# Reordering item 0's weighings and biases and one down group where half 1 enters the second experts

## The chip, the cores and the metric

The kernel runs on the eight cores of one Trainium2 chip. Each core computes one of the eight batch rows (256 tokens of 128 channels) with no exchange between cores. The metric is the device time of a run, in microseconds, which is the time of its slowest core. Float32 is used throughout.

## The reference, cut to what matters

Two transformer layers run one after the other: attention 0 (16 heads, with a learned position term), a mixture of 8 experts, attention 1, and a second mixture of experts of four layers. The change lies in the last part, which per layer computes:

```python
logits = einsum('bsh,he->bse', x, rw) + rb
probs = softmax(logits); vals, idx = top_k(probs, 2); vals = vals / vals.sum(-1)
xhat = (x - mean) * rsqrt(var + EPS)
xe = xhat[None] * g[:, None, None, :] + b[:, None, None, :]          # per expert, 4 experts
h = gelu(einsum('ebsh,ehf->ebsf', xe, w1) + b1)                     # 128 -> 512
y = einsum('ebsf,efh->ebsh', h, w2) + b2                            # 512 -> 128
x = einsum('bse,ebsh->bsh', comb, x[None] + y)                      # comb: the two kept weights
```

Before the first of these layers stands `h = layernorm(x) * (1 + cb) + sb`, the entry, and after the last `x + gb * h`.

## The kernel before, in words

The order of the work of each engine is written out by hand in `build`, as one list of calls for each engine; the engines meet through semaphores. Nothing is reordered at run time on the vector, scalar and GpSimd engines.

The 256 tokens are two halves of 128. In the second experts, the work on one half in one layer is an **item**: items 0 and 1 are halves 0 and 1 in layer 0, items 2 and 3 the same halves in layer 1, up to item 7. Each item has four experts, and one expert of one item is a **group** g = 4i + e, so there are 32 groups. Groups 0 to 3 are item 0, groups 4 to 7 are item 1.

What is done for a group or an item, with the lines that stand in the profile:

- `pe_up` (L1314): 4 matmuls of the source, recorded as 8, of the scaled input by the first weight. It waits for `xe_first` (expert 0) or `xe_later` (experts 1 to 3).
- `act_gelu` (L1324): 4 activations on ScalarE.
- `pe_down` (L1340): 4 matmuls, recorded as 8, into one of two PSUM banks that alternate. It waits for the gelu, and for `tw_done` at g - 1 or more: the weighing of group g - 2, which read the same bank, has to be done.
- `dve_bias` (L1356): acc = b2 * comb + acc. It waits for the weighing before it, and for expert 0 for the router's weights `comb_ready`.
- `dve_weigh` (L1368): acc = y * comb + acc. It waits for the down group and the bias, and raises `tw_done`.
- `dve_stats` (L1150, L1152, L1154), `pool_root` (L1158 on GpSimd) and `dve_apply` (L1162): the normalisation of an item.
- `pe_turn` (L1262): the transpose of the normalised item. `dve_first` (L1268 and the copy L1275) then writes the scaled input of expert 0 and a copy for the rest, and `pool_later` (L1268 on GpSimd) writes the scaled inputs of experts 1 to 3 from that copy.
- `pe_logits` (L1285): the router's matmul from that copy, then on VectorE `dve_logits` (L1295, L1297, L1301), `find_best` (L243), `take_pair` (L248), `mark_pair` (L254). On GpSimd `exp` (L261, L264), then on VectorE `weights` (L271 to L289), which ends in `comb_ready`.

The entry of half 1 goes: `a1.pe_out` (L1132) gives the attention's output, `a1.dve_x` (L1137) adds it to x, `pe_enter` (L1225) turns it, `dve_enter_stats`, the root on GpSimd and `dve_enter_apply` normalise it, `enter` (L1239, L1241) scales and shifts it, and then item 1's own `dve_stats`, root, `dve_apply`, `pe_turn` and `dve_first` follow. `dve_keep_x` (L1244) copies the turned x for the end of the kernel; nothing waits for it here.

GpSimd's list from there is: root of the entry, root of item 1, `pool_later` of group 5, `exp` of item 1, `pool_later` of groups 6 and 7, root of item 2, and so on. ScalarE's is gelu 1, the attention's last copy, gelu 2, gelu 3, and so on. Both lists stay as they are. All weights of these stages have been loaded before.

The two waits that speak of the weighings are these:

```python
def pe_down(self, pe, g):
    if g < NG - 1:
        pe.wait_ge(self.gelu_done, g + 1)
    since(pe, self.tw_done, g - 1)
```

Of the kernel before, what the change touches and what calls it, by code (L numbers as in the profile page):

```python
# [53 lines left out]
LY, E1, F1 = 4, 4, 512  # L54
# [1403 lines left out]
def build(nc, k):  # L1458
# [20 lines left out]
    setup, a0, e0, a1, e1 = Setup(k), Attention0(k, norms), Experts0(k, norms), Attention1(k, norms), Experts1(k)  # L1479
# [175 lines left out]
    def _(dve):  # L1655
# [172 lines left out]
        e1.r.weights(dve, 0)  # L1828
        e1.dve_bias(dve, 0)
        a1.dve_x(dve, 1)  # L1830
        e1.dve_enter_stats(dve, 1)
        e1.dve_enter_apply(dve, 1)
        e1.enter(dve, 1)
        e1.dve_stats(dve, 1)
        e1.dve_weigh(dve, 0)
        e1.dve_apply(dve, 1)
        e1.dve_keep_x(dve, 1)
        e1.dve_bias(dve, 1)
        e1.dve_weigh(dve, 1)
        e1.dve_first(dve, 1)  # L1840
        e1.dve_bias(dve, 2)
        e1.dve_weigh(dve, 2)
        e1.dve_logits(dve, 1)
        e1.r.find_best(dve, 1)
        e1.r.take_pair(dve, 1)
# [33 lines left out]
    def _(pe):  # L1879
# [180 lines left out]
        a1.pe_out(pe, 1)  # L2060
        e1.pe_up(pe, 2)
        e1.pe_enter(pe, a1, 1)
        e1.pe_up(pe, 3)
        e1.pe_down(pe, 1)
        e1.pe_down(pe, 2)
        e1.pe_turn(pe, 1)
        e1.pe_down(pe, 3)
        e1.pe_logits(pe, 1)
        for g in range(E1, NG):
            i, e = g // E1, g % E1  # L2070
            more = i + 1 < ITEMS
            e1.pe_up(pe, g)
            if g > E1:
                e1.pe_down(pe, g - 1)
            if more and e == 2:
                e1.pe_turn(pe, i + 1)
            if more and e == 3:
                e1.pe_logits(pe, i + 1)
# [110 lines left out]
```

How the kernel before makes its waits and increments, by code:

```python
def since(eng, sem, value):  # L94
    if value > 0:
        eng.wait_ge(sem, value)
# [69 lines left out]
    def dve_center(self, dve, at, src, dst):  # L166
        dve.wait_ge(self.sums, 3 * at + 1)
        dve.tensor_tensor(dst, src, self.bank(at)[:, 0:P], ALU.subtract).then_inc(self.steps, 1)
# [1 line left out]
    def dve_square(self, dve, at, dst):  # L170
        dve.wait_ge(self.steps, 5 * at + 1)
        dve.tensor_tensor(self.squares, dst, dst, ALU.mult).then_inc(self.steps, 1)
# [1 line left out]
    def pe_var(self, pe, at):  # L174
        pe.wait_ge(self.steps, 5 * at + 2)
        pe.matmul(self.bank(at)[:, P:P + 1], self.squares, self.k.mean_mat[:, 0:1], start=True, stop=True)\
          .then_inc(self.sums, 1)
# [1 line left out]
    def dve_eps(self, dve, at):  # L179
        dve.wait_ge(self.sums, 3 * at + 2)
        since(dve, self.rooted, at)
        dve.tensor_scalar(self.plus_eps, self.bank(at)[:, P:P + 1], EPS, None, ALU.add).then_inc(self.steps, 1)
# [1 line left out]
    def pool_root(self, pool, at):  # L184
        pool.wait_ge(self.steps, 5 * at + 3)
        pool.tensor_tensor(self.rstd, self.plus_eps, self.k.neg_half, ALU.pow).then_inc(self.rooted, 1)
# [1 line left out]
    def pe_wide(self, pe, at):  # L188
        pe.wait_ge(self.rooted, at + 1)
        widen(pe, self.k, self.bank(at)[:, 2 * P:3 * P], self.rstd).then_inc(self.sums, 1)
# [1 line left out]
    def dve_scale(self, dve, at, dst):  # L192
        dve.wait_ge(self.sums, 3 * at + 3)
        dve.tensor_tensor(dst, dst, self.bank(at)[:, 2 * P:3 * P], ALU.mult).then_inc(self.steps, 1)
# [188 lines left out]
    def act_distances(self, act):  # L383
        act.wait_ge(self.k.pool_set, 2)
        for n in range(2):
```

## Time and profile before

| what | value |
|---|---|
| median of 3 runs | 238.08 us (237.58 to 238.31) |
| the profiled execution's own time | 240.51 us |
| its span, the slowest core (core 4) | 238.7 us |
| spans of the eight cores, core 0 to core 7 | 234.6, 235.6, 235.3, 235.1, 238.7, 235.6, 236.0, 234.3 us |
| mean granted TensorE clock, core 0 to core 7 | 0.992, 0.999, 0.991, 0.992, 0.992, 1.000, 0.999, 0.991 |
| PE busy on core 4 | 219.5 us, 92% of the span |
| VectorE, ScalarE, GpSimd busy on core 4 | 158.0, 110.6, 67.1 us |

A span runs from the first to the last instruction of one core; the execution's own time is 1.8 us more than its slowest span. PE is the matmul queue of TensorE, DVE is VectorE, ACT is ScalarE, POOL is GpSimd. A timeline row gives the start in us from the core's first instruction, the duration, the engine, the line, what is written from what, how many instructions were merged, and in brackets how long the engine had been idle and what ended it. The second experts take the span from about 168 us to the end.

### The profile page before, as it was taken

To read this page: it belongs to the slowest core of one execution; us is meant where nothing else is said; L and a number is where in the kernel's file an instruction comes from. 1 tells how busy PE (TensorE), PEld (TensorE's weight loads), DVE (VectorE), ACT (ScalarE), POOL (GpSimd) and SP (SyncE) were. 2 spreads that over 40 slices of the span, in tenths; PEclk is the share of its full clock that TensorE was granted. 3 is DMA by queue.
4 is the path that set the end of the run, shared out by engine and by line. 5 is a ranking of instruction groups with operands and counts; after the bars stand their busy time and mean duration, and the time that the engine had idled before them with its cause. 6 is when DMAs were issued, how large, how long until landed. Compare 5 with 4: busy or idle time off the path is not lost.

```text
span 238.7 us, 5289 instructions; the slowest of 8 cores (234.3 to 238.7 us)
## 1 busy us (share of the span) xinstructions
PE 219.5 (92%) x1887; PEld 192.2 (81%) x1887; DVE 158.0 (66%) x619; ACT 110.6 (46%) x289; POOL 67.1 (28%) x109
## 2 busy tenths in 40 slices
PE   8998988699898987899999989999969999999994
PEld 7987945464686666899999978888768999999994
DVE  2387576367846689647787754573657687777874
ACT  6522233248622492202125554576451566655662
POOL 4578333001520622203010000021314154523540
PEclk9999999999999999999999999999997999999999
DMA  6869999400600069996000013000000000000000
GB/s 178 181 155 203 203 310 340 149 0 4 246 0 1 3 217 296 318 321 258 0 4 0 3 33 143 4 1 0 3 0 0 3 1 3 1 3 1 3 11 11
DMA packets 8361, 21.56 MB, mean 90 GB/s; under 512 B 1712, under 2 KB 6064, under 8 KB 7696
## 3 DMA queue, kind: packets, MB, share of 16 engines
q1 hardware_dynamic: 7616, 20.31, 28.7%
q10 hardware_dynamic: 720, 0.92, 1.6%
q8 instruction: 15, 0.25, 0.4%
q14 instruction: 10, 0.08, 0.1%
HBM read 18.21 MB, written 0.13 MB: 77 GB/s over the span
## 4 chain that ended last, share of the span: by engine, by line
PE 80%; DVE 11%; ACT 3%; issue 3%; POOL 1%; DVEq 0%
PE bank L1314 12%; PE bank L1340 12%; PE bank L821 8%; PE bank L592 7%; PE bank L138 6%; PE bank L608 4%; PE bank L853 4%; PE bank L454 3%; PE bank L499 3%; PE bank L1077 3%; PE bank L1005 2%; PE bank L727 2%; PE bank L564 2%; PE bank L1044 2%; PE bank L741 2%
## 5 line engine op out<-in xcount | busy, mean ns | idle before, releaser
L1324 ACT ACTIVATE scores<-bank,pars 128x128 f32<-128x128 f32 x128 | 36.4, 370 | 27.5 <-PE bank L1314 27.5
L1340 PE MATMUL bank<-e_w,scores 128*128 128x128 f32 x256 | 34.4, 279 | 2.5 <-DVE scores L1368 2.2
L1314 PE MATMUL bank<-scores,e_w 128*128 128x128 f32 x256 | 35.3, 283 | 0.0
L1340 PEld LDWEIGHTS bank<-e_w,scores 128*128 128x128 f32 x256 | 31.5, 194 | 3.1 <-issue 2.6
L1314 PEld LDWEIGHTS bank<-scores,e_w 128*128 128x128 f32 x256 | 32.1, 197 | 0.2 <-issue 0.2
L821 PE MATMUL bank<-qk,e_w 128*128 128x128 f32 (+1 forms) x192 | 26.0, 278 | 0.0
L821 PEld LDWEIGHTS bank<-qk,e_w 128*128 128x128 f32 (+1 forms) x192 | 22.9, 182 | 0.7 <-issue 0.3
L592 PE MATMUL bank<-e_w,mlp_w 128*128 128x256 f32 (+4 forms) x88 | 20.7, 357 | 3.0 <-DVE e_w L579 1.6
L830 ACT ACTIVATE rope_parts<-bank 128x256 f32<-128x256 f32 (+1 forms) x24 | 9.1, 381 | 28.9 <-PE bank L821 24.1
L592 PEld LDWEIGHTS bank<-e_w,mlp_w 128*128 128x128 f32 x88 | 14.1, 189 | 8.1 <-ACT e_w L574 5.4
L574 ACT ACTIVATE e_w<-bank 64x256 f32<-64x256 f32 (+4 forms) x22 | 7.4, 338 | 28.2 <-PE bank L564 28.2
L138 PE MATMUL bank<-spare 128*128 128x128 f32 x96 | 17.1, 322 | 1.0 <-DVE spare L1656 1.0
L186 POOL TENSOR_TENSOR rstd<-var_plus_eps,neg_half 128x1 f32<-128x1 f32 x6 | 3.3, 551 | 47.8 <-DVE var_plus_eps L182 47.8
L1268 POOL TENSOR_SCALAR scores<-scores,pars 128x128 f32<-128x128 f32 x24 | 10.8, 456 | 21.0 <-DVE scores L1275 21.0
L138 PEld LDWEIGHTS bank<-spare 128*128 128x128 f32 x96 | 14.3, 223 | 2.5 <-DVE spare L1656 1.0
L662 POOL TENSOR_TENSOR logits_probs<-logits_probs,inv_row_sum 128x256 f32<-128x256 f32 (+5 forms) x8 | 7.9, 994 | 28.3 <-DVE inv_row_sum L669 28.3
L579 DVE COPY e_w<-bank 64x256 f32<-64x256 f32 (+4 forms) x22 | 8.3, 379 | 10.1 <-PE bank L564 9.7
L1368 DVE SCALAR_TENSOR_TENSOR scores<-bank,r_comb,scores 128x128 f32<-128x128 f32 x30 | 10.5, 349 | 6.3 <-PE bank L1340 5.9
L1029 ACT ACTIVATE logits_probs<-logits_probs 128x128 f32<-128x128 f32 (+1 forms) x32 | 12.3, 445 | 4.5 <-DVE logits_probs L1019 4.4
L600 ACT ACTIVATE hidden<-bank,cols 128x512 f32<-128x512 f32 (+4 forms) x22 | 13.1, 595 | 1.4 <-PE bank L592 1.4
L608 PE MATMUL bank<-hidden,mlp_w 128*64 128x256 f32 (+4 forms) x88 | 12.6, 366 | 0.8 <-ACT hidden L600 0.8
L838 DVE SCALAR_TENSOR_TENSOR rope_parts<-rope_parts,bank 128x256 f32<-128x256 f32 (+1 forms) x24 | 9.9, 414 | 4.9 <-ACT rope_parts L830 4.9
(183 smaller groups left out, 429.4 us busy)
## 6 DMA issues: line engine op xcount, KB each, us to landing
e_w<-in_e_w SPq DMA_DIRECT2D x4, 2048.0 KB, 19.7
e_w<-in_e_w SPq DMA_DIRECT2D x4, 960.0 KB, 11.7
e_w<-kerple_shifted SPq DMA_DIRECT2D x2, 1024.0 KB, 11.7
e_w<-in_w_qk SPq DMA_DIRECT2D x4, 256.0 KB, 6.0
e_w<-in_b_rows SPq DMA_DIRECT2D x1, 1024.0 KB, 5.0
a_w<-in_a_w SPq DMA_DIRECT2D x1, 849.0 KB, 6.5
e_w<-kerple_shifted SPq DMA_DIRECT2D x2, 256.0 KB, 3.8
w_v_o<-in_w_v SPq DMA_DIRECT2D x1, 512.0 KB, 14.8
```

Of the source, the lines that this page charges most:

```text
L138: pe.matmul((k.spare_ps if bank is None else bank)[:, 0:P], k.spare, k.spare, start=True, stop=True)
L592: mm = pe.matmul(side_by_side(self.hid_ps[n % 2][:, a * w:a * w + w], STEPS[n]), weights, step_columns(values, STEPS[n]), start=True, stop ...
L600: act.activation(self.hid[:, n % 2, 0:2 * w], self.hid_ps[n % 2][:, 0:2 * w], ACT.Gelu, bias=self.cols[:, 3:4])\
L608: mm = pe.matmul(self.step_ps(n)[64 * half:64 * half + 64, 0:w], self.w2, self.hid[:, n % 2, half * w:half * w + w], start=False, stop=Tru ...
L821: mm = pe.matmul(self.up_place(h, u)[:, j, a, :], self.w[:, e, c0:c0 + n], self.xe[:, e, :], start=True, stop=True)
L838: dve.scalar_tensor_tensor(self.linear[0:n, at % 2], self.tanh[0:n, at % 2], 1.0, a[:, :, 0, :], ALU.add, ALU.mult)\
L1029: op = act.activation(self.probs[:, at % self.SLOTS, cols], self.masked[:, at % self.MASKED, cols], ACT.Exp, scale=-1.0, bias=self.low[:, ...
L1268: return eng.tensor_scalar(self.xe[:, g % self.XS, :], src, self.par(l, e), self.par(l, E1 + e), ALU.mult, ALU.add)
L1314: mm = pe.matmul(self.h_ps[g % self.UPS][:, P * fc:P * fc + P], self.w[:, i // HALVES, e, P * fc:P * fc + P], self.xe[:, g % self.XS, :], ...
L1324: op = act.activation(self.hid[:, g % self.HS, fc, :], self.h_ps[g % self.UPS][:, P * fc:P * fc + P], ACT.Gelu, bias=self.par(i // HALVES, ...
L1340: mm = pe.matmul(self.y_ps[g % 2][:, 0:P], self.hid[:, g % self.HS, fc, :], self.w[:, i // HALVES, e, F1 + P * fc:F1 + P * fc + P], start= ...
L1368: dve.scalar_tensor_tensor(dst, y, comb, self.acc, ALU.mult, ALU.add).then_inc(self.tw_done, 1)
```

## The change

On VectorE, the weighing of group 0 and the bias of group 1 move from behind item 1's statistics to ahead of the entry's statistics. The weighing of group 1 takes the place that the weighing of group 0 had. The bias of group 2 moves to ahead of `dve_first` of item 1, and the copy `dve_keep_x` goes behind the weighing of group 2. On TensorE, down 1 goes ahead of up 3, and the router's matmul of item 1 goes from ahead of up 4 to behind it. No instruction is added or taken away.

```diff
@@ VectorE's list
         e1.dve_bias(dve, 0)
         a1.dve_x(dve, 1)
+        e1.dve_weigh(dve, 0)
+        e1.dve_bias(dve, 1)
         e1.dve_enter_stats(dve, 1)
         e1.dve_enter_apply(dve, 1)
         e1.enter(dve, 1)
         e1.dve_stats(dve, 1)
-        e1.dve_weigh(dve, 0)
+        e1.dve_weigh(dve, 1)
         e1.dve_apply(dve, 1)
+        e1.dve_bias(dve, 2)
+        e1.dve_first(dve, 1)
+        e1.dve_weigh(dve, 2)
         e1.dve_keep_x(dve, 1)
-        e1.dve_bias(dve, 1)
-        e1.dve_weigh(dve, 1)
-        e1.dve_first(dve, 1)
-        e1.dve_bias(dve, 2)
-        e1.dve_weigh(dve, 2)
         e1.dve_logits(dve, 1)
@@ TensorE's list
         e1.pe_up(pe, 2)
         e1.pe_enter(pe, a1, 1)
+        e1.pe_down(pe, 1)
         e1.pe_up(pe, 3)
-        e1.pe_down(pe, 1)
         e1.pe_down(pe, 2)
         e1.pe_turn(pe, 1)
         e1.pe_down(pe, 3)
-        e1.pe_logits(pe, 1)
         for g in range(E1, NG):
             i, e = g // E1, g % E1
             more = i + 1 < ITEMS
             e1.pe_up(pe, g)
+            if g == E1:
+                e1.pe_logits(pe, 1)
             if g > E1:
                 e1.pe_down(pe, g - 1)
```

## Rows read from the trace of the kernel before

**Rows 1.** The page's fourth part, the chain that ended last, by line
```profile
PE bank L1314 12%; PE bank L1340 12%; PE bank L821 8%; PE bank L592 7%; PE bank L138 6%; PE bank L608 4%; PE bank L853 4%; PE bank L454 3%; PE bank L499 3%; PE bank L1077 3%; PE bank L1005 2%; PE bank L727 2%; PE bank L564 2%; PE bank L1044 2%; PE bank L741 2%
```

**Rows 2.** Spans and mean granted TensorE clock of the cores
```profile
core 4: 238.7 us, clock 0.992
...
core 6: 236.0 us, clock 0.999
```

**Rows 3.** The chain of waits of core 4, in order of time: start, us, what
```profile
177.97 0.36 DVE scores L1368
...
178.47 1.14 PE bank L1340 x8
```

**Rows 4.** Timeline of core 5, PE, 170 to 195 us
```profile
172.98 0.27 PE L1225 MATMUL bank<-cols,x 128*128 128x128 f32 x1
173.09 1.06 PE L1314 MATMUL bank<-scores,e_w 128*128 128x128 f32 x8
173.98 1.06 PE L1340 MATMUL bank<-e_w,scores 128*128 128x128 f32 x8
176.86 1.13 PE L1340 MATMUL bank<-e_w,scores 128*128 128x128 f32 x8 [1.83 <-DVE scores L1368]
177.83 0.27 PE L1262 MATMUL bank<-cols,scores 128*128 128x128 f32 x1
178.50 1.13 PE L1340 MATMUL bank<-e_w,scores 128*128 128x128 f32 x8 [0.40 <-DVE scores L1368]
179.47 0.28 PE L1285 MATMUL bank<-pars,scores 128*128 128x4 f32 x2
179.61 2.03 PE L1314 MATMUL bank<-scores,e_w 128*128 128x128 f32 x16
181.98 1.16 PE L1340 MATMUL bank<-e_w,scores 128*128 128x128 f32 x8 [0.34 <-ACT scores L1324]
182.98 1.06 PE L1314 MATMUL bank<-scores,e_w 128*128 128x128 f32 x8
...
184.76 0.27 PE L1262 MATMUL bank<-cols,scores 128*128 128x128 f32 x1
```

**Rows 5.** Timeline of core 5, DVE, 170 to 195 us
```profile
172.29 0.35 DVE L1137 SCALAR_TENSOR_TENSOR x<-bank,mod,x 128x128 f32<-128x128 f32 x1 [0.36 <-PE bank L1132]
173.29 0.30 DVE L1150 BATCH_NORM_STATS2 token_stats<-bank 128x6 f32<-128x128 f32 x1 [0.65 <-PE bank L1225]
...
176.37 0.35 DVE L1368 SCALAR_TENSOR_TENSOR scores<-bank,r_comb,scores 128x128 f32<-128x128 f32 x1
177.10 0.35 DVE L1162 TENSOR_SCALAR scores<-scores,token_mean_var,token_rstd 128x128 f32<-128x128 f32 x1 [0.38 <-POOL token_rstd L1158]
...
178.28 0.40 DVE L1268 TENSOR_SCALAR scores<-bank,pars 128x128 f32<-128x128 f32 x1
178.59 0.28 DVE L1275 COPY scores<-bank 128x128 f32<-128x128 f32 x1
...
179.89 0.22 DVE L1301 SCALAR_TENSOR_TENSOR r_values<-bank,e_sigma,e_shift 128x4 f32<-128x4 f32 x1
...
183.45 0.35 DVE L1162 TENSOR_SCALAR scores<-scores,token_mean_var,token_rstd 128x128 f32<-128x128 f32 x1
```

**Rows 6.** Timeline of core 5, POOL: the scaled inputs of groups 6 and 7
```profile
181.96 0.87 POOL L1268 TENSOR_SCALAR scores<-scores,pars 128x128 f32<-128x128 f32 x2
```

**Rows 7.** Core 5, busy time and clock of a stretch (PE, PEld, DVE, ACT, POOL, clock, DMA share, GB/s)
```profile
190.00:200.00 10.00, 10.00 (x92) 10.00 (x91) 7.69 (x33) 6.46 (x24) 4.24 (x9) 1.00 0.01 2
```

**Rows 8.** Timeline of core 4, PE: the entry's transpose, and item 2's
```profile
174.58 0.27 PE L1225 MATMUL bank<-cols,x 128*128 128x128 f32 x1
...
187.92 0.27 PE L1262 MATMUL bank<-cols,scores 128*128 128x128 f32 x1
```

**Rows 9.** Core 4, the same columns as rows 7, a stretch of 2 us
```profile
182.00:184.00 2.00, 2.00 (x10) 2.00 (x11) 1.71 (x8) 0.06 (x1) 1.35 (x2) 0.51 0.00 0
```

**Rows 10.** Core 2, the same columns, a stretch of 2 us
```profile
178.00:180.00 2.00, 2.00 (x12) 2.00 (x11) 1.00 (x6) 0.00 (x0) 0.48 (x2) 0.53 0.00 0
```

## The prediction, made before the changed kernel was run

> **What bounds the kernel now.** I read the page's chain by line first: the two biggest shares of the chain that ended last are up and down groups of the second experts, 12% each, and only then the earlier stages [rows 1]. So whatever delays TensorE in this stage delays the end. Then the spans and clocks of the cores: core 4 sets the time with 238.7 us, the next is core 6 with 236.0 us, and core 4 has the lower mean clock of the two [rows 2]. Then core 4's chain of waits around the change: a weighing on DVE at 177.97, and behind it a down group on PE at 178.47 [rows 3]. That DVE row is the weighing of group 0: group 0's down was long done, but its weighing stood behind the entry's and item 1's statistics, and down 2 may not overwrite its bank before it. Core 4 is disturbed just here by a lower clock, so I take the durations from core 5, which kept the full clock.
>
> Core 5's PE timeline shows three holes [rows 4]. Down 1 starts at 173.98 and down 2 only at 176.86, after 1.83 us idle, ended by a weighing. Turn 1 starts at 177.83, then down 3 at 178.50 after 0.40 us idle, ended by the weighing of group 1. Then the router's matmul at 179.47, up 4 and up 5 from 179.61, and down 4 at 181.98 after 0.34 us idle for gelu 4. From up 6 at 182.98 on PE is full, as the stretch from 190 to 200 shows with 10.00 of 10 us [rows 7]. So every microsecond gained at up 6 and kept to turn 2 (184.76 [rows 4]) should stay to the end.
>
> **What the holes do to the clock.** Core 4 ran at 0.51 of the clock from 182 to 184 us [rows 9] and core 2 at 0.53 from 178 to 180 [rows 10], that is at 1.2 instead of 2.4 GHz; a third core, core 3, showed the same and five did not. In each it came after the two holes of 1.83 and 0.40 us with one down group between. Its price is in the distance from the entry's transpose to turn 2: 187.92 - 174.58 = 13.34 us on core 4 [rows 8], against 184.76 - 172.98 = 11.78 us on core 5 [rows 4], so 1.56 us.
>
> **The change part by part, on core 5's rows.**
>
> *Weighing 0 and bias 1 ahead of the entry's statistics.* a1's x starts at 172.29 and the statistics at 173.29, with 0.65 us idle for the transpose [rows 5]. Two instructions of about 0.35 us go into that hole. A weighing can start some 0.27 us behind the instruction before it (weighing 1 against first 1 had such a step; a full 0.35 is the other bound), so weighing 0 starts at 172.56 to 172.64, bias 1 waits for it and starts at about 172.95 to 173.03, and the statistics can start at 173.25 to 173.38. Cost: 0 to 0.1 us, I take 0. The cover is thin: were the hole gone, the pair would cost 0.7 us on the chain.
>
> *Weighing 1 in weighing 0's old slot* (176.37 [rows 5]): the same duration, and it ends before the root lets `dve_apply` start at 177.10. Down 1, which it needs, runs by then from 173.09. Cost 0.
>
> *Down 1 ahead of up 3.* Gelu 1 is long done. The two groups of 0.89 us change places between 173.09 and 174.87. Nothing waits early for up 3: gelu 3 is needed only by down 3. Cost 0.
>
> *Down 2* now needs weighing 0, done at about 172.9, and gelu 2. It follows up 3 at once, 174.87 to 175.76. The hole before it is gone; what is late next is turn 1.
>
> *Turn 1* waits for `dve_apply`, which starts at 177.10 and lasts 0.35, so it ends at 177.45; the step from a DVE end to a PE start in the chain is 178.47 - 177.97 - 0.36 = 0.14 us [rows 3], so turn 1 starts at 177.59 instead of 177.83. The new hole is 175.76 to 177.59, or 1.66 us when the drain of 0.17 is taken off (1.06 long against steps of 0.89).
>
> *Down 3* needs weighing 1 (done at 176.72) and gelu 3: it follows turn 1 with no wait at 177.70, and takes 0.97 as the first group after a hole. The 0.40 us hole is gone.
>
> *First 1 and up 4.* Turn 1 ends at 177.86, bias 2 (from 177.36) is through by 177.70, so first 1 starts at 177.90 instead of 178.28 and ends at 178.30. Its copy, 0.31 later, ends at 178.49 instead of 178.87 [rows 5]. Up 4 starts behind down 3 at 178.67 instead of 179.61: 0.94 us earlier.
>
> *Router's matmul behind up 4.* It starts at 178.67 + 0.89 = 179.56, where it started at 179.47. So the router of item 1 gains nothing: its matmul ends at 179.84 and r_values starts at about 179.88, against 179.89 [rows 5]. Weighing 2 and keep_x, now in front of it on DVE, are over by 179.0. In front of down 4 the 0.14 us of the matmul fills part of the hole for gelu 4: down 4 starts at 180.95 to 181.04.
>
> *Where the gain is cut.* GpSimd does the exponentials of item 1 only after r_values, and the scaled inputs of groups 6 and 7 behind them, at 181.96, two in 0.87 us [rows 6]. The first ends at 182.40. Before, up 6 at 182.98 did not notice. Now PE would be ready for it at about 182.0, but its input is there only at 182.4, plus a step of 0.04 to 0.14 us: up 6 at 182.5. So of 0.95 us only **0.5 us** is left. Item 2's apply starts at 183.45 as before [rows 5], ends at 183.80, and turn 2 would start at 184.76 - 0.5 = 184.26: 0.3 us to spare. Keep_x has no waiter.
>
> Sum of the order: -0.5 us on every core (bounds -0.3, if the statistics slip by 0.1 and the steps are long, and -0.95, if GpSimd's input comes sooner than I think).
>
> *The clock.* Between the end of up 3 and down 4 there were holes of 1.83, 0.40 and 0.34 us; now they are about 1.66, 0.25 and 0.4, none of them close behind another, and before the first one stand down 1, up 3 and down 2 without a gap. On each core that kept its clock before, PE stood idle 1.83 us, a lone down group came, and then 0.40: that the longest hole shrinks, and a second one right behind it goes, speaks for fewer falls. I expect that no core falls here. Worth 1.56 us on a core that fell before, nothing on the others.
>
> There is a rule that speaks against the change. Turn 1 is a transpose, and now stands alone behind the long hole. The Trainium skill, TensorE: Matmul & The Clock Gate, section Part 4: PE-mode transpose, says that a transpose does not count as TensorE being busy in the way a matmul does. By that rule the hole would last from 175.76 to 177.70, 1.94 us instead of 1.66, about what there was from down 1's last matmul to down 2 before. No row here tells turn 1 apart from other work.
>
> **Against the runs.** In the profiled execution core 4 would go from 238.7 to 238.7 - 0.5 - 1.56 = 236.6 us, still the slowest, as core 6 goes to 235.5. The execution would go from 240.51 to 238.4. But the median of the runs, 238.08, is 2.4 us below the profiled execution, so in them the slowest core was not as late as core 4 was here. Whether it had lost its clock I can't see: then the gain is 2.06, else 0.5. As three of eight cores fell and a fall makes a core likelier to be the slowest, I take half of the 1.56, 0.8 us: 238.08 - 0.5 - 0.8 = **236.8 us**, with 236.0 and 237.6 as the ends of this case.
>
> **The rivals.**
>
> A. *The order helps, the clock falls as often as before.* For it: the new hole with turn 1 behind it is as long as the old. Against: no second hole follows. Time 238.08 - 0.5 = 237.6 us. A fallen core also has the router's matmul behind a slow up 4, which leaves some 0.3: 237.8.
>
> B. *The gain is given back on the way: nothing remains.* GpSimd's input for up 6, or the router's weights with item 2's apply, take longer than in these rows, because the exponentials now start while PE is a group further. Each 0.1 us by which r_values slips costs 0.1 at up 6. At 0.5 us of slip the order is worth 0 and only the clock is left: 237.3 to 238.1 us. For it: values and exponentials do not start earlier at all. Against: their rows stay as they are.
>
> C. *Slower.* The single hole of 1.66 us, plus the transpose that no matmul stands before, lets the clock fall also on the cores that kept it. It decides if the fall comes on the core that is last anyway. Price: the other half of the 1.56 us, 0.8, plus up to 0.8 more if the slowest core was one with a full clock, less 0.3: 238.08 + 0.8 - 0.3 = 238.6, up to 239.3 us; I say 238.9. For it: the page's rule and the new hole's place. Against: five of eight cores kept their clock through 1.83 and 0.40 us.
>
> D. *It doesn't do what it says:* the hole before down 2 was for another cause than weighing 0. Against: down 2 starts 0.14 us after that weighing's end on core 4 [rows 3], and the brackets of core 5 name it [rows 4]. Then 238.1 us; counted with B.
>
> **Chances.** Forecast 0.64, A 0.15, B with D 0.13, C 0.08. About 0.3%, 0.7 us, is what a measurement of this kernel can tell from no change, so faster means below 237.4 and slower above 238.8. The forecast is faster in nearly nine cases of ten (236.0 to 237.4 of its 236.0 to 237.6), B now and then: 0.62. C above 238.8 in most: 0.06. The rest, 0.32, is within. The range reaches from 235.9, the full gain with 0.1 more, over A and most of B to 238.2; C and some surplus of gain stay out.
>
> **What the profile of after would show.** Right: PE's down 2 starts with no idle before it; the one hole before turn 1 is 1.6 to 1.7 us and ends by DVE L1162; the router's matmul starts within 0.1 us of its old distance from the entry's transpose (6.49 us, now 6.58); up 6 waits for POOL L1268 some 0.3 to 0.5 us; from the entry's transpose to turn 2 each core takes 11.2 to 11.4 us, and no core shows a clock of about 0.5 between them. Wrong: the entry's statistics start more than 1.1 us after a1's x (the pair is not hidden); up 6 starts with no wait (then the order is worth up to 0.95); a low clock on three or more cores (A, C); turn 2 waits for item 2's apply (B).

## The result and the profile after

The changed kernel takes 237.03 us (median of 22 runs) against 238.32 us for the kernel before (22 runs of the same sessions). The ratio is 0.9952 with a 95% interval from 0.9937 to 0.9968: faster by about half a per cent. The forecast was 236.8 us in a range from 235.9 to 238.2. Its 1.28 us of gain was taken from 238.08 us; here the medians differ by 1.29 us and the ratio makes it 1.1 us. Some executions of any version are slow ones, most of them 20 to 30 us longer with a die's cores at a low clock (two of the 22 before, none after), and ratios, intervals and mean spans leave these out.

The profiled execution after has its slowest core at 236.2 us. These are the spans and mean clocks of four of its cores, to be read against [rows 2]:

```profile
core 0: 234.3 us, clock 0.993
...
core 4: 235.1 us, clock 1.000
...
core 6: 236.2 us, clock 0.999
core 7: 235.3 us, clock 1.000
```

Core 0's 0.993 does not come from the entry. Its low clock lies at the kernel's start, before any work that the change touches. From 170 to 190 us it is 1.00. Its windows of 8 to 10 and 20 to 22 us (columns as in [rows 7]):

```profile
8.00:10.00 2.00, 2.00 (x12) 2.00 (x11) 1.00 (x5) 1.46 (x3) 1.52 (x1) 0.50 0.77 224
20.00:22.00 2.00, 1.58 (x14) 1.35 (x14) 1.96 (x3) 0.84 (x2) 1.72 (x3) 1.00 0.97 183
```

Now the timeline of core 4's TensorE at the entry of half 1, to be laid beside [rows 4]. The entry's transpose happens to start at nearly the same time (172.99 against 172.98), so the times compare line by line:

```profile
172.99 0.27 PE L1225 MATMUL bank<-cols,x 128*128 128x128 f32 x1
173.10 1.06 PE L1340 MATMUL bank<-e_w,scores 128*128 128x128 f32 x8
173.99 1.06 PE L1314 MATMUL bank<-scores,e_w 128*128 128x128 f32 x8
174.88 1.06 PE L1340 MATMUL bank<-e_w,scores 128*128 128x128 f32 x8
177.51 0.33 PE L1262 MATMUL bank<-cols,scores 128*128 128x128 f32 x1 [1.57 <-DVE scores L1162]
177.68 1.06 PE L1340 MATMUL bank<-e_w,scores 128*128 128x128 f32 x8
178.58 1.06 PE L1314 MATMUL bank<-scores,e_w 128*128 128x128 f32 x8
179.47 0.28 PE L1285 MATMUL bank<-pars,scores 128*128 128x4 f32 x2
179.61 1.14 PE L1314 MATMUL bank<-scores,e_w 128*128 128x128 f32 x8
180.86 1.16 PE L1340 MATMUL bank<-e_w,scores 128*128 128x128 f32 x8
182.36 1.16 PE L1314 MATMUL bank<-scores,e_w 128*128 128x128 f32 x8 [0.34 <-POOL scores L1268]
183.35 1.06 PE L1340 MATMUL bank<-e_w,scores 128*128 128x128 f32 x8
184.25 0.27 PE L1262 MATMUL bank<-cols,scores 128*128 128x128 f32 x1
```

What to see. Down 2 follows up 3 at 174.88 with no bracket: the 1.83 us behind weighing 0 is gone. One hole of 1.57 us is left, ended by `dve_apply`. Up 4 starts at 178.58 instead of 179.61, a gain of 1.03 us. Then up 6 waits 0.34 us for GpSimd, a wait that did not exist before, and starts at 182.36 instead of 182.98, which leaves 0.62 us. As the first group behind a wait it takes 0.99 us up to down 5 instead of 0.89, so 0.10 us more goes. Turn 2 starts at 184.25 instead of 184.76: 11.26 us after the entry's transpose instead of 11.78. So half of the gain made at up 4 is lost again by the end of up 6.

VectorE and GpSimd of the same core, to be laid beside [rows 5, 6]:

```profile
172.30 0.35 DVE L1137 SCALAR_TENSOR_TENSOR x<-bank,mod,x 128x128 f32<-128x128 f32 x1 [0.36 <-PE bank L1132]
172.56 0.34 DVE L1368 SCALAR_TENSOR_TENSOR scores<-bank,r_comb,scores 128x128 f32<-128x128 f32 x1
172.94 0.35 DVE L1356 SCALAR_TENSOR_TENSOR scores<-e_w,r_comb,scores 128x128 f32<-128x128 f32 x1
173.30 0.30 DVE L1150 BATCH_NORM_STATS2 token_stats<-bank 128x6 f32<-128x128 f32 x1
...
177.88 0.41 DVE L1268 TENSOR_SCALAR scores<-bank,pars 128x128 f32<-128x128 f32 x1 [0.16 <-PE bank L1262]
...
179.79 0.22 DVE L1301 SCALAR_TENSOR_TENSOR r_values<-bank,e_sigma,e_shift 128x4 f32<-128x4 f32 x1 [0.62 <-PE bank L1285]
```

```profile
181.86 0.87 POOL L1268 TENSOR_SCALAR scores<-scores,pars 128x128 f32<-128x128 f32 x2
```

The moved pair fits into the hole between a1's x and the statistics and delays nothing: x to statistics takes 1.00 us before and after. `dve_first` is 0.40 us earlier, but r_values only 0.10 us, because VectorE now waits 0.62 us for the router's matmul, which stands behind up 4. GpSimd's inputs for groups 6 and 7 follow r_values by 2.07 us in both kernels.

Two other numbers make the order's worth exact. All eight cores of the profile after take 11.26 us (11.25 to 11.27 in the repeats) from the entry's transpose to turn 2. From that transpose to the end of the span, the cores that kept the clock there took 62.6 us before and take 62.1 us now; the three that fell before took 64.1 to 64.2. So what is gained at turn 2 is kept to the end, and no core falls at the entry in these profiles. What differs from core to core and from run to run is when the entry is reached: from 170.9 to 174.6 us over the cores of the profile before, 171.6 to 174.1 after. That is decided in the first 14 us, ahead of everything that the change touches; the last section shows how. The metric takes the latest core.

### The profile page after: what moved, and what is told of

Read it like the earlier page. It is cut to its first block, busy times and chain, and to the rows that moved or that the text cites. A ratio compares the mean times of both kernels' runs of the same rounds, so it can differ in the third digit from the quotient of the medians.

```text
span 236.2 us, 5289 instructions; the slowest of 8 cores (233.7 to 236.2 us)
## 1 busy us (share of the span) xinstructions
PE 218.3 (92%) x1887; PEld 191.0 (81%) x1887; DVE 157.8 (67%) x619; ACT 110.5 (47%) x289; POOL 66.9 (28%) x109
## 4 chain that ended last, share of the span: by engine, by line
PE 79%; DVE 11%; issue 4%; ACT 3%; POOL 2%; DVEq 0%; POOLq 0%
PE bank L1314 11%; PE bank L1340 11%; PE bank L821 8%; PE bank L592 7%; PE bank L138 6%; PE bank L608 4%; PE bank L853 4%; PE bank L454 3%; PE bank L499 3%; PE bank L1077 3%; PE bank L1005 2%; PE bank L727 2%; PE bank L564 2%; PE bank L1044 2%; PE bank L741 2%
## 5 line engine op out<-in xcount | busy, mean ns | idle before, releaser
L1314 PE MATMUL bank<-scores,e_w 128*128 128x128 f32 x256 | 34.6, 278 | 0.3 <-POOL scores L1268 0.3
L1340 PE MATMUL bank<-e_w,scores 128*128 128x128 f32 x256 | 33.8, 275 | 0.1
L1314 PEld LDWEIGHTS bank<-scores,e_w 128*128 128x128 f32 x256 | 31.1, 192 | 0.7 <-POOL scores L1268 0.5
```

Source lines behind the costliest of these rows:

```text
L1314: mm = pe.matmul(self.h_ps[g % self.UPS][:, P * fc:P * fc + P], self.w[:, i // HALVES, e, P * fc:P * fc + P], self.xe[:, g % self.XS, :], ...
L1340: mm = pe.matmul(self.y_ps[g % 2][:, 0:P], self.hid[:, g % self.HS, fc, :], self.w[:, i // HALVES, e, F1 + P * fc:F1 + P * fc + P], start= ...
```

## The experiments

Below, "the distance" is the time from the entry's transpose to turn 2 (11.78 us before, 11.26 after). "Mean span" is the mean over all cores of the runs that count, which varies less than the slowest core does: 235.10, 235.18 and 235.05 us for the kernel before in three sessions (33, 35 and 27 runs), 233.96 us for the kernel after. Its standard error is 0.03 to 0.12 us.

**The change again.** No edit.

> The changed kernel once more, on the chip that the next three run on. Theory (the order is worth 0.52 us on every core, and the clock no longer falls at the entry, worth 1.56 us on a core that fell): 11.26 us from the entry's transpose to turn 2 on all eight cores, none at half clock between them; 1.0 to 1.4 us under the kernel before. Rival (the whole gain is the order, the clock is chance): some core shows 12.8 us or so again, and the runs lie 0.5 us under the kernel before.

237.01 us, ratio 0.9958 (0.9933 to 0.9982), 0.8 us under the median before of 237.85. The distance is 11.25 to 11.27 us on all eight cores, none at half clock. The medians differ by less than the 1.0 us that was expected at least, the mean spans by 1.14 us. The rival's 0.5 us does not fit the mean spans, nor its fallen cores the profile. A further repeat on another chip:

> The changed kernel, as the measure for the next two on the same chip: 11.26 us from the entry's transpose to turn 2 on all eight cores, 1.0 to 1.3 us under the kernel before.

236.97 us, ratio 0.9958 (0.9942 to 0.9974), mean span 234.00 us, the same distances.

**TensorE's list alone.** VectorE's list is that of before.

```diff
-        e1.pe_up(pe, 3)
         e1.pe_down(pe, 1)
+        e1.pe_up(pe, 3)
...
-        e1.pe_logits(pe, 1)
...
+            if g == E1:
+                e1.pe_logits(pe, 1)
```

> TensorE's list of the changed kernel with VectorE's list of the kernel before. Theory (the gain comes from the weighings alone): down 2 waits for weighing 0 as before (1.83 us idle) and down 3 for weighing 1, and since the router's matmul now stands behind up 4 its values come 0.8 us later than before the change and up 6 waits for GpSimd: 12.1 us to turn 2 instead of 11.78, so 0.3 us slower than before, and the clock falls on some cores. Rival (TensorE's order brings part of the gain): 11.5 us or less.

238.45 us, ratio 1.0018 (0.9992 to 1.0044): not told apart from the kernel before by its runs, but its mean span is 235.49 us, 0.4 more. TensorE of core 0, whose entry's transpose starts at 171.54:

```profile
175.43 1.13 PE L1340 MATMUL bank<-e_w,scores 128*128 128x128 f32 x8 [1.83 <-DVE scores L1368]
...
177.07 1.13 PE L1340 MATMUL bank<-e_w,scores 128*128 128x128 f32 x8 [0.40 <-DVE scores L1368]
...
181.81 1.16 PE L1314 MATMUL bank<-scores,e_w 128*128 128x128 f32 x8 [0.33 <-POOL scores L1268]
...
183.70 0.27 PE L1262 MATMUL bank<-cols,scores 128*128 128x128 f32 x1
```

Both old holes are there, and the new one too. The distance is 12.16 us, 0.38 longer than before, and 13.8 us on two cores that fell to half clock. So TensorE's part of the change brings nothing by itself. The wait for GpSimd points at the router's matmul behind up 4, and the next two runs take the two parts of it one by one. VectorE's list alone was not run.

**Down 1 behind up 3 again**, all else as changed.

```diff
-        e1.pe_down(pe, 1)
         e1.pe_up(pe, 3)
+        e1.pe_down(pe, 1)
```

> The changed kernel with up 3 ahead of down 1 again, as before the change. Theory (this swap costs and brings nothing, weighing 1 needs down 1 only at 3.4 us after the entry's transpose): 11.26 us to turn 2 as with the changed kernel, same time. Rival (the part of the title, the down group ahead of the up group, is what frees PE): the hole before turn 1 grows or weighing 1 waits, 0.3 us or more is lost.

Every core has the distance 11.26 us and the hole of 1.57 us: the swap is worth nothing in the trace. The runs: 237.41 us, ratio 0.9975 (0.9951 to 0.9999), mean span 234.16. In the median that is 0.4 us above the changed kernel of the same session and in the mean span 0.2 us, more than twice its error of 0.09. The trace shows no cause for it, at the entry or from there to the end (62.1 us as with the change); it stays open.

**The router's matmul ahead of up 4 again**, all else as changed.

```diff
         e1.pe_down(pe, 3)
+        e1.pe_logits(pe, 1)
...
-            if g == E1:
-                e1.pe_logits(pe, 1)
```

> The changed kernel with the router's matmul of item 1 back ahead of up 4. Theory (the router and GpSimd's exponentials behind it cut the gain from 0.95 to 0.52 us, because the matmul stands behind up 4): r_values starts about 6.3 us after the entry's transpose instead of 6.80, up 6 has no wait for GpSimd, down 4 comes 0.2 us later, and from the entry's transpose to turn 2 it is 10.9 to 11.0 us, 0.3 us under the changed kernel. Rival (the hole before up 6 is made elsewhere, by gelu 4 and down 4): 11.4 us, as up 4 and all behind it come 0.14 us later.

TensorE of core 1 (the entry's transpose at 171.63), then r_values of the same core:

```profile
176.16 0.33 PE L1262 MATMUL bank<-cols,scores 128*128 128x128 f32 x1 [1.57 <-DVE scores L1162]
176.32 1.06 PE L1340 MATMUL bank<-e_w,scores 128*128 128x128 f32 x8
177.22 0.35 PE L1285 MATMUL bank<-pars,scores 128*128 128x4 f32 x2
177.43 2.03 PE L1314 MATMUL bank<-scores,e_w 128*128 128x128 f32 x16
179.80 1.16 PE L1340 MATMUL bank<-e_w,scores 128*128 128x128 f32 x8 [0.34 <-ACT scores L1324]
180.79 1.06 PE L1314 MATMUL bank<-scores,e_w 128*128 128x128 f32 x8
```

```profile
177.93 0.22 DVE L1301 SCALAR_TENSOR_TENSOR r_values<-bank,e_sigma,e_shift 128x4 f32<-128x4 f32 x1
```

r_values comes 6.30 us after the entry's transpose instead of 6.80, the wait for GpSimd is gone, and the hole is at gelu 4 again. The distance is 10.95 us, 0.31 less than with the change, and 61.7 to 61.8 us remain from there to the end instead of 62.1. This settles what cut the gain: the router's chain, through the place of its matmul. But the time did not follow: 236.97 us, ratio 0.995 (0.9926 to 0.9973), mean span 233.88. One of the eight cores, core 0, fell to half clock at the entry (11.97 us):

```profile
180.00:182.00 2.00, 2.00 (x12) 2.00 (x11) 1.69 (x9) 0.86 (x4) 1.61 (x3) 0.50 0.00 0
```

**The same with `dve_keep_x` behind the router's steps.**

```diff
-        e1.dve_keep_x(dve, 1)
         e1.dve_logits(dve, 1)
         e1.r.find_best(dve, 1)
         e1.r.take_pair(dve, 1)
         e1.r.mark_pair(dve, 1)
+        e1.dve_keep_x(dve, 1)
```

> The changed kernel with the router's matmul back ahead of up 4 and the copy dve_keep_x of item 1 behind the router's steps on VectorE. Theory (with the matmul ahead of up 4, up 6 no longer hangs on the router): r_values comes 0.2 us earlier still, but up 6 does not, so 10.9 to 11.0 us to turn 2 as without moving the copy. Rival (the router still sets up 6): 10.7 us.

r_values comes 6.06 us after the entry's transpose, 0.24 us earlier still, and the distance stays 10.95 us on every core: with the matmul ahead, the router has room. 236.82 us, ratio 0.9951 (0.9925 to 0.9976), mean span 233.86. No core fell in this profile, but falls seem to come back with the matmul ahead of up 4: in the runs of this version and of the one before it, 4 and 5 cores of 96 have a mean clock of 0.985, which one fall alone does not give (0.990 to 0.993), against one of 352 in the changed kernel's. The changed kernel with spare matmuls, further down, has 2 of 96, so the lists do not settle it.

**`dve_first` late again**, all else as changed.

```diff
+        e1.dve_keep_x(dve, 1)
         e1.dve_bias(dve, 2)
-        e1.dve_first(dve, 1)
         e1.dve_weigh(dve, 2)
-        e1.dve_keep_x(dve, 1)
+        e1.dve_first(dve, 1)
```

> The changed kernel with dve_first of item 1 behind keep_x, bias 2 and weighing 2, as far back as before the change. Theory: dve_first starts 0.4 us later (5.3 us after the entry's transpose instead of 4.89), up 4 and all behind it some 0.2 us later, 11.45 us to turn 2, since the rest is covered by down 3. Rival (down 3 covers all of it, first 1's place is worth nothing): 11.26 us.

`dve_first` starts at 5.30 us, the distance is 11.52 us: its place is worth 0.26 us, a little more than I expected. 237.58 us, ratio 0.9991 (0.9969 to 1.0013), mean span 234.46, 0.46 above the changed kernel measured beside it, with an error of 0.14: the trace accounts for 0.26 of it.

**Spare matmuls in the old hole.** The kernel before, nothing moved. The spare results are read by nobody.

```diff
         e1.pe_down(pe, 1)
+        keep_warm(pe, k, 7, b[0])
         e1.pe_down(pe, 2)
```

> The kernel before with 7 spare matmuls (14 records, some 1.56 us) in the hole ahead of down 2; their result is read by nobody. Theory (the clock falls because of the holes of 1.83 and 0.40 us, and its loss is the larger part of the gain): 11.78 us from the entry's transpose to turn 2 on every core, none at half clock between them, and 0.6 to 0.9 us under the kernel before with nothing moved. Rival (the falls are chance and belong to no hole): cores at half clock as before, and the same time.

TensorE of core 0, the spare matmuls and down 2:

```profile
175.46 1.73 PE L138 MATMUL bank<-spare 128*128 128x128 f32 x14
177.46 1.13 PE L1340 MATMUL bank<-e_w,scores 128*128 128x128 f32 x8 [0.27 <-DVE scores L1368]
```

The hole of 1.83 us is down to 0.27 us, the distance is 11.78 to 11.79 us on all eight cores, none fell, and 62.6 us remain to the end on each. 237.54 us, ratio 0.9967 (0.9946 to 0.9989), mean span 234.50 against 235.18: 0.68 us from the clock alone, without moving one instruction. Of the slowest core's time it is 0.65 us. The second hole, 0.40 us ahead of down 3, is still there in this run.

**Transposes in the old hole.**

```diff
         e1.pe_down(pe, 1)
+        for _ in range(14):
+            pe.transpose(b[0][:, 0:P], k.spare, k.ident)
         e1.pe_down(pe, 2)
```

> The kernel before with 14 transposes of the spare tile, one record each, in the same hole instead of the 7 matmuls. If a transpose is not work as a matmul is for the clock (the Trainium skill, TensorE: Matmul & The Clock Gate, Part 4: PE-mode transpose): some of the eight cores fall to half clock as in the kernel before, 13.3 us to turn 2, and the runs are as slow as before. If a transpose counts as a matmul does: 11.78 us on every core, and the time of the run with spare matmuls.

TensorE of core 0, the transposes and down 2:

```profile
173.70 1.69 PE L2066 MATMUL bank<-cols,spare 128*128 128x128 f32 x14
175.70 1.13 PE L1340 MATMUL bank<-e_w,scores 128*128 128x128 f32 x8 [0.30 <-DVE scores L1368]
```

No core of eight fell, 11.78 to 11.80 us each. 237.66 us, ratio 0.9974 (0.9951 to 0.9996), mean span 234.51: the same as with matmuls.

**Spare matmuls in the new hole**, in the changed kernel ahead of turn 1.

```diff
         e1.pe_down(pe, 2)
+        keep_warm(pe, k, 6, b[0])
         e1.pe_turn(pe, 1)
```

> The changed kernel with 6 spare matmuls (12 records, 1.34 us) in its hole ahead of turn 1. Theory (the clock no longer falls in the changed kernel): nothing more to gain, 11.26 us to turn 2 on every core and the time of the changed kernel. Rival (falls remain in some of its runs): 0.3 us or more under the changed kernel.

Distance 11.26 us everywhere, 237.24 us, ratio 0.997 (0.9949 to 0.9992), mean span 234.02: nothing more to gain, as the changed kernel had no falls at the entry in its profiles.

**Both: the router's matmul ahead of up 4 and spare matmuls in the new hole.**

```diff
         e1.pe_down(pe, 2)
+        keep_warm(pe, k, 6, b[0])
         e1.pe_turn(pe, 1)
         e1.pe_down(pe, 3)
+        e1.pe_logits(pe, 1)
...
-            if g == E1:
-                e1.pe_logits(pe, 1)
```

> The changed kernel with the router's matmul of item 1 back ahead of up 4, and 6 spare matmuls (12 records) in the hole ahead of turn 1. Theory (the 0.31 us that the matmul's old place brings in the trace did not reach the runs, 236.97 against 237.01 us, because the clock falls again now and then, as on one core of the profile): 10.95 us to turn 2 on all eight cores, no core at half clock, and 0.2 to 0.4 us under the changed kernel, the best of all so far. Rival (the trace's 0.31 us is given back later in the kernel): the time of the changed kernel, 0 to 0.1 us from it.

The trace is as expected: 10.95 us and 61.7 to 61.8 us to the end on every core, none at half clock. The runs are not: 237.09 us, ratio 0.9967 (0.9944 to 0.9989), where the changed kernel beside it gave 236.97. The mean span is 233.84 against 234.00, 0.16 less with an error of 0.12. So neither the expected 0.2 to 0.4 us nor its absence is shown. "Given back later" is out, since the 0.31 us stands at the end of each core's trace. What may hide it is when the cores reach the entry (means of 171.9 and 171.4 us in the profiles of this run and of the repeat beside it), and it can't be settled with so few runs. Of all versions none is measurably better than the changed kernel.

## Why the prediction was right, and where a term was off

*What bounds.* Down 2 waited for weighing 0, down 3 for weighing 1. Right: with the weighings moved both waits are gone, with TensorE's list alone both are there. So rival D, another cause for the hole, is out.

*The pair ahead of the statistics costs 0.* Right to the row: 1.00 us from x to statistics in both.

*Down 1 ahead of up 3 costs and brings 0.* Right by the trace, 11.26 us either way; its runs came out 0.2 us higher in the mean span with no cause found.

*Turn 1.* Forecast 0.14 us behind `dve_apply`, measured 0.06 (177.51 against an end of 177.45). The step was taken from one row of the chain that stands ahead of a down group; ahead of this transpose it is shorter. The hole is therefore 1.57 us and not 1.66.

*Down 3.* Forecast 0.97 us up to the next group, because it would be the first behind a hole; measured 178.58 - 177.68 = 0.90 us. Turn 1 stands between the hole and it. This is 0.07 of the 0.09 us by which up 4 gains 1.03 us and not 0.94.

*The router.* Forecast to gain nothing, r_values at 179.88; it came at 179.79. Up 4 was earlier than forecast and the matmul behind it too, and r_values started 0.04 us after the matmul's end. GpSimd's inputs came 0.10 us earlier with it.

*The gap before down 4.* Put at about 0.25 us among the holes, measured 180.86 - 179.61 - 1.14 = 0.11 us. The prediction's own rows gave that: with down 4 at 180.95 and up 5 over at 178.67 + 0.89 + 0.14 + 1.14 = 180.84, 0.11 us is left. Down 4 starts 2.28 us after up 4, as in its early bound, where it was 2.37 before; 0.09 us of that is gelu 4, which starts 1.09 us after up 4 instead of 1.18. Why it does with the small matmul behind up 4 is not shown.

*The gain is cut at up 6.* Right in the mechanism: a wait of 0.34 us for GpSimd (forecast 0.3 to 0.5, taken as 0.4). That 0.52 us is left at turn 2, where 0.5 was forecast, is partly luck: up 6 starts at 182.36 and not at 182.5, and the 0.10 us that up 6 takes longer as the first group behind a wait was not in the sum. Putting the matmul back, which brought r_values 0.50 us forward, took the wait away and gave 0.31 us. What I had as fixed was a choice of the change.

*The clock.* Right in kind: no core fell at the entry in any profile of the changed kernel (three profiles of eight cores) or of its three variants that keep the weighings early and the matmul behind up 4, against three of eight cores before, and filling the old hole removes the falls with nothing moved. In size it was set at half of 1.56 us, 0.8, a choice and not a sum; the experiment gives 0.68 on the mean span. With the order's 0.52 that makes 1.20, against 1.14 measured between mean spans. The lists of the runs agree: of the cores of the kernel before, 66 to 70% show a mean clock below 0.9965, and 10 to 14% one so low (below 0.9885) that one fall does not give it; for the changed kernel 38 to 47%, and one core of 352. What is left is the fall at the start, which hits a core some four times in ten. This is also how the clock reaches the metric: in about half of the 95 runs before, a core with such a low clock was the slowest one, in the 44 after once. Which part of the old pattern makes the clock fall, the longer hole of 1.83 us, the second of 0.40 us or how close they stand, no run separates; it is shown that filling the first is enough.

*The rivals.* A (falls as before) and C (more falls, slower) are out. B (0.5 us slip at up 6) is out: r_values did not slip but came 0.10 us earlier. The rule that I set beside A and C is from the Trainium skill, TensorE: Matmul & The Clock Gate, Part 4: PE-mode transpose, by which a transpose does not count as TensorE being busy in the way a matmul does. It does not hold for these float32 transposes: 14 of them in the hole kept the clock as 14 matmul records did, with mean spans of 234.51 and 234.50 us. The measurement decides.

## What to carry to other kernels

When TensorE is full after some point, look for what its waits there hang on: here two small weighings stood on VectorE behind a chain that had nothing to do with them, and a hole of 0.65 us ahead of them had room for the pair. Follow the gain to the next thing that will be late, since half of it was lost to a chain that nobody had waited for. And look at each core's clock beside its holes: here the falls behind two short holes cost 0.68 us of mean span, more than the 0.52 us that the new order brings by itself, and spare matmuls in the hole priced that in one run.

## What the runs showed of the hardware

The clock did not fall by one hole of 1.57 us, but did after holes of 1.83 and 0.40 us with one down group between, on 3 cores of 8 before, and on 2 of 8 with TensorE's list alone. With the router's small matmul (4 columns) between down 3 and up 4 and a hole of 1.57 us ahead it fell on 1 of 8. A fallen core ran at 0.50 to 0.53 for some microseconds and lost 1.56 us or a little more before the change, but only 1.02 us (11.97 against 10.95) in that last case. There up 4 and up 5 took 3.52 us instead of 2.03, but in that time gelu 4 was done, and the wait of 0.34 us for it ahead of down 4 is gone.

The start of the kernel decides when a core reaches the entry, and there are three kinds of start. In the repeat on another chip five cores executed 28 to 30 matmul records from 8 to 12 us at a clock of 1.00 and reached the entry's transpose at 170.8 to 171.0 us. Two cores executed 20 and 22, with 0.58 in the clock column, and reached it at 171.7 and 172.1 us: the fall at the start cost them about 1 us. Core 6 executed 20 as well, though its clock column says 1.00, and reached it at 173.2 us; its span of 235.3 us is the longest of that profile. The four longest spans of the profile after (cores 1, 4, 6 and 7, 235.1 to 236.2 us) are of this third kind, with 20 records each, and so are cores 1, 4, 5 and 6 of the profile before. So a mean clock of 1.000 is no sign of an undisturbed core here, the pace of the matmuls is. The next microseconds of this kernel's metric, some 2 us between the first kind and the third, lie there; no run here tried for them.
